# A one-hot table lookup on TensorE: one fp32 matmul, or an fp32r matmul on a table split into high and low parts

**Profile.** The page is one execution under the profiler, slowest core; times in us unless marked ns, Lnnn a source line. Parts: engine busy times, 40 slices in busy tenths (PEclk is TensorE's granted clock), DMA queues, the critical chain, the costliest instruction groups (busy, mean ns, idle before and its releaser), DMA issues.

```text
span 252.4 us, 3013 instructions
## 1 busy us (share of the span) xinstructions
PE 232.3 (92%) x1236; PEld 82.2 (33%) x1236; DVE 168.2 (67%) x160; ACT 15.3 (6%) x24; POOL 102.2 (40%) x110
## 2 busy tenths in 40 slices
PE   0689999999999969999998799999959999999995
PEld 0233333333333323333332333333323333333441
DVE  0978608787787848787887487887783788870000
ACT  2000100000000000000000000000000000000032
POOL 5788777777777777777774000000000000000000
PEclk9999999999999999999999999999997999999999
DMA  6999229995111111111110000000000000000000
GB/s 178 298 329 390 75 49 273 384 373 147 27 29 26 26 26 28 26 26 26 29 26 21 0 3 1 0 3 0 0 0 3 0 0 3 0 0 0 0 3 0
DMA packets 9314, 17.83 MB, mean 71 GB/s; under 512 B 2787, under 2 KB 3431, under 8 KB 9301
## 3 DMA queue, kind: packets, MB, share of 16 engines
q1 hardware_dynamic: 5972, 14.23, 17.3%
q0 software_dynamic: 3328, 3.41, 5.5%
HBM read 17.63 MB, written 0.00 MB: 70 GB/s over the span
## 4 chain that ended last, share of the span: by engine, by line
PE 89%; DVE 4%; issue 3%; DMA 2%; SPq 1%; ACT 1%; DVEq 0%
PE bil L324 44%; PE z_ps L338 24%; PE t_ps L292 9%; PE bil L356 4%; PE t_ps L304 3%; DVE prod L264 3%; PE bil L376 3%; DMA late<-tbl_dram 2%; PE bil L370 1%; DVE late L270 1%; SPq L186 0%; ACT prod L230 0%; ACT x_t L222 0%; PE t_ps L384 0%; SPq L181 0%
## 5 line engine op out<-in xcount | busy, mean ns | idle before, releaser
L264 DVE TENSOR_TENSOR prod<-bil,x_t 128x1024 f32<-128x1024 f32 x128 | 148.2, 1217 | 50.4 <-PE bil L324 50.4
L324 PE MATMUL bil<-x_t,k_sb 64*128 64x512 f32 x512 | 122.4, 609 | 0.0
L171 POOL DMA_INDIRECT x_rows<-tbl_dram,ids_sb x104 | 101.6, 977 | 32.6 <-issue 31.4
L338 PE MATMUL z_ps<-prod,pick 128*32 128x512 f32 x512 | 62.6, 607 | 7.4 <-DVE late L270 7.4
L324 PEld LDWEIGHTS bil<-x_t,k_sb 64*128 64x128 f32 x512 | 46.0, 187 | 68.9 <-issue 46.4
L292 PE MATMUL t_ps<-k_sb,late 125*64 125x512 f32 x96 | 23.0, 635 | 9.0 <-DMA late<-tbl_dram 8.3
L338 PEld LDWEIGHTS z_ps<-prod,pick 128*32 128x32 f32 x512 | 13.7, 109 | 50.9 <-DVE prod L264 27.3
L250 DVE TENSOR_SCALAR k_sb<-late,hot_row 125x1024 f32<-125x1024 int32 x24 | 17.2, 749 | 7.3 <-DMA late<-ids_hot_dram 5.0
L222 ACT ACTIVATE x_t<-t_ps 128x512 f32<-128x512 f32 x16 | 9.6, 598 | 188.4 <-PE t_ps L304 156.8
L292 PEld LDWEIGHTS t_ps<-k_sb,late 125*64 125x64 f32 x96 | 7.8, 146 | 23.3 <-issue 19.7
L356 PE MATMUL bil<-late 128*128 128x512 f32 x24 | 10.8, 601 | 0.0
(11 more groups left out here) (13 smaller groups left out, 2.7 us busy)
## 6 DMA issues: line engine op xcount, KB each, us to landing
k_sb<-kpairs_dram SPq DMA_DIRECT2D x16, 512.0 KB, 11.5
x_rows<-tbl_dram,ids_sb POOLq DMA_INDIRECT x104, 2.4
late<-ids_hot_dram SPq DMA_DIRECT2D x3, 512.0 KB, 6.4
late<-tbl_dram SPq DMA_DIRECT2D x6, 224.0 KB
late<-dense_rows_dram SPq DMA_DIRECT2D x4, 256.0 KB, 8.7
late<-w_dram SPq DMA_DIRECT2D x4, 256.0 KB
w_sb<-w_dram SPq DMA_DIRECT2D x4, 128.0 KB
late<-tbl_dram SPq DMA_DIRECT2D x6, 26.0 KB
```

Of the source, the lines that this page charges most:

```text
L171: nc.gpsimd.indirect_dma_start(x_rows[:, n % X_SLOTS, c, half * EMB:(half + 1) * EMB], None, tables[2 * k + half], bass.IndirectOffsetOnAx ...
L264: nc.vector.tensor_tensor(prod[:, g % PROD_SLOTS, :, :], bil[:, g % BIL_SLOTS, :, :], x, MULT).then_inc(prod_done, 1)
L324: last = nc.tensor.matmul(bil[:, g % BIL_SLOTS, t, :], k_sb[rows, g // CHUNK, g % CHUNK * P:(g % CHUNK + 1) * P], x_t[rows, moving, :], st ...
L338: last = nc.tensor.matmul(z_ps[strip * STRIP:(strip + 1) * STRIP, :], pick[:, STRIP - 2 - 2 * s:2 * STRIP - 2 - 2 * s], prod[:, g % PROD_S ...
```

**Old kernel.**

| what | us |
|---|---|
| time, median of 3 runs | 255.15 (254.9 to 257.34) |
| the profiled execution | 254.19 |
| its span | 252.4 |
| TensorE busy | 232.3 (92%), weight loads 82.2 |
| VectorE busy | 168.2 (67%) |
| ScalarE busy | 15.3 (6%) |
| GpSimd busy | 102.2 (40%) |
| mean granted TensorE clock | 0.993 of full speed |

**Computes.**

```python
e = jnp.stack([tbl_0[ids[:, 0]], tbl_1[ids[:, 1]], ..., tbl_31[ids[:, 31]]], axis=1)   # 512 x 32 x 64
p = e[:, row_idx, :]          # row_idx, col_idx: the 496 pairs i < j
q = e[:, col_idx, :]
z = jnp.einsum('bpe,fpe,bpf->bp', p, kernel, q)
h = jnp.concatenate([z, dense_ctx], axis=1)
h = jnp.maximum(h @ W_top1 + b_top1, 0.0)
h = jnp.maximum(h @ W_top2 + b_top2, 0.0)
y = h @ W_top3                # 512 x 1
```

**Modification.** The lookups' operands become fp32r. Each table is split: ScalarE copies it, rounded to fp32r, into `hot_split` (the high part), and VectorE writes the fp32 table minus that (the low part) beside it. A matmul now holds 128 columns of the table, 64 high and 64 low, so the two features no longer lie side by side in the array, and each fills a PSUM tensor of its own (`t_ps` and `z_ps`). After a couple's 16 matmuls, ScalarE copies the low halves from PSUM to SBUF and VectorE adds them to the high halves, into `x_t`. The one-hots, before in the last 8 slots of `k_sb`, get memory that overlaps `k_last`, so 4 chunks of `k` instead of 8 are loaded before the lookups end. VectorE's order in the first steps changes with it.

```diff
--- before.py
+++ after.py
@@ -3,9 +3,11 @@
 from contextlib import ExitStack
 
 F32 = mybir.dt.float32
+F32R = mybir.dt.float32r
 I32 = mybir.dt.int32
 MULT = mybir.AluOpType.mult
 ADD = mybir.AluOpType.add
+SUB = mybir.AluOpType.subtract
 IS_EQUAL = mybir.AluOpType.is_equal
 NOT_EQUAL = mybir.AluOpType.not_equal
 COPY = mybir.ActivationFunctionType.Copy
@@ -59,7 +61,8 @@
 PROD_SLOTS = 8
 BIL_SLOTS = 3
 HOT_SLOTS = 8
-HOT_AT = CHUNKS - HOT_SLOTS
+TABLE_SLOTS = 4
+K_FIRST = 4
 WEIGHTS_AT = 10
 
 
@@ -95,7 +98,14 @@
         hot_row = sb("hot_row", [P, HOT_CHUNKS])
         ident = sb("ident", [P, P])
         x_t = sb("x_t", [P, COUPLES, BATCH])
-        k_sb = sb("k_sb", [P, CHUNKS, CHUNK * P])
+
+        lookups = ExitStack()
+        one_hot = lookups.enter_context(nc.sbuf_tensor("one_hot", [P, HOT_SLOTS, 2, BATCH], F32R))
+        hot_split = lookups.enter_context(nc.sbuf_tensor("hot_split", [P, TABLE_SLOTS, HOT_CHUNKS, 2, EMB], F32R))
+        lookups.close()
+        k_last = sb("k_last", [P, CHUNKS - K_FIRST, CHUNK * P])
+        k_first = sb("k_first", [P, K_FIRST, CHUNK * P])
+        hot_low_sb = sb("hot_low_sb", [EMB, 2, BATCH])
         prod = sb("prod", [P, PROD_SLOTS, 2, BATCH])
         pick = sb("pick", [P, 2 * STRIP - 2])
         late = sb("late", [P, 3, BLOCKS, BATCH])
@@ -109,11 +119,12 @@
         y_sb = sb("y_sb", [P, P])
 
 
-
         early = late[:, :, :, :].rearrange("p a b n -> p (a b) n")
         hot_ids = early[:, 0:2 * len(HOT), :].bitcast(I32)
         hot_table = early[:, 2 * len(HOT):4 * len(HOT), :].rearrange("p f (c e) -> p f c e", e=EMB)
-        one_hot = k_sb[:, HOT_AT:CHUNKS, :].rearrange("p s (f b) -> p s f b", f=2)
+
+        def k_chunk(q):
+            return k_first[:, q, :] if q < K_FIRST else k_last[:, q - K_FIRST, :]
 
         h2_t = prod[:, 0, :, :]
         h1_t = prod[:, 1:3, :, :].rearrange("p a b n -> p (a b) n")
@@ -121,6 +132,8 @@
         bil = ctx.enter_context(nc.psum_tensor("bil", [P, BIL_SLOTS, 2, BATCH], F32))
         z_ps = ctx.enter_context(nc.psum_tensor("z_ps", [P, BATCH], F32))
         t_ps = ctx.enter_context(nc.psum_tensor("t_ps", [P, BATCH], F32))
+
+        hot_bank = (t_ps, z_ps)
 
         ids_in = sem("ids_in")
         dense_in = [sem(f"dense_in{g}") for g in range(BLOCKS)]
@@ -133,7 +146,11 @@
         rows_numbered = sem("rows_numbered")
         hot_ids_in = [sem(f"hot_ids_in{n}") for n in range(len(HOT))]
         hot_table_in = [sem(f"hot_table_in{n}") for n in range(len(HOT))]
+        hot_high = sem("hot_high")
+        hot_low = sem("hot_low")
         hot_made = sem("hot_made")
+        hot_copied = sem("hot_copied")
+        hot_added = sem("hot_added")
         hot_used = sem("hot_used")
         x_made = sem("x_made")
         x_ready = sem("x_ready")
@@ -187,23 +204,23 @@
                                      rows[first:last, :, :]).then_inc(hot_table_in[n], 16)
 
             def load_k(q):
-                sp.dma_start(k_sb[:, q, :], kpairs[q, :, :]).then_inc(k_in[q], 16)
+                sp.dma_start(k_chunk(q), kpairs[q, :, :]).then_inc(k_in[q], 16)
 
             load_hot(0)
             load_hot(1)
             load_k(0)
             load_hot(2)
-            for q in range(1, HOT_AT):
+            for q in range(1, K_FIRST):
                 load_k(q)
 
             sp.wait_ge(hot_used, HOT_CHUNKS * len(HOT))
-            for q in range(HOT_AT, CHUNKS):
+            for q in range(K_FIRST, CHUNKS):
                 load_k(q)
-                if q < HOT_AT + BLOCKS:
-                    g = q - HOT_AT
+                if K_FIRST + 2 <= q < K_FIRST + 2 + BLOCKS:
+                    g = q - K_FIRST - 2
                     sp.dma_start(dense_sb[:, g, :], dense_rows[:, g, :]).then_inc(dense_in[g], 16)
-                else:
-                    g = q - HOT_AT - BLOCKS
+                elif q >= K_FIRST + 2 + BLOCKS and q < K_FIRST + 2 + 2 * BLOCKS:
+                    g = q - K_FIRST - 2 - BLOCKS
                     sp.dma_start(w1_sb[:, g, :], w1[:, g, :]).then_inc(weights_in, 16)
                     sp.dma_start(w2_sb[:, g, :], w2[:, g, :]).then_inc(weights_in, 16)
             for dst, src in ((b1_sb[:, :], b1), (b2_sb[:, :], b2), (w3_sb[:, :, :], w3)):
@@ -214,12 +231,28 @@
 
         @block.scalar
         def _(act):
+            def split_table(f):
+                act.wait_ge(hot_table_in[f // 2], 64)
+                if f >= TABLE_SLOTS:
+                    act.wait_ge(hot_used, HOT_CHUNKS * ((f - TABLE_SLOTS) // 2 + 1))
+                nc.scalar.activation(hot_split[0:HOT_PARTS, f % TABLE_SLOTS, :, 0, :], hot_table[0:HOT_PARTS, f, :, :],
+                                     COPY).then_inc(hot_high, 1)
+
+            for f in range(TABLE_SLOTS):
+                split_table(f)
             for c in range(COUPLES):
                 if c in HOT:
-                    act.wait_ge(hot_used, HOT_CHUNKS * (HOT.index(c) + 1))
+                    n = HOT.index(c)
+                    act.wait_ge(hot_used, HOT_CHUNKS * (n + 1))
+                    if n >= 1:
+                        act.wait_ge(hot_added, 2 * n)
+                    for h in range(2):
+                        nc.scalar.activation(hot_low_sb[:, h, :], hot_bank[h][EMB:P, :], COPY).then_inc(hot_copied, 1)
+                    for f in range(TABLE_SLOTS + 2 * n, min(TABLE_SLOTS + 2 * n + 2, 2 * len(HOT))):
+                        split_table(f)
                 else:
                     act.wait_ge(x_made, GATHERED.index(c) + 1)
-                nc.scalar.activation(x_t[:, c, :], t_ps[:, :], COPY).then_inc(x_ready, 1)
+                    nc.scalar.activation(x_t[:, c, :], t_ps[:, :], COPY).then_inc(x_ready, 1)
             act.wait_ge(weights_in, 16 * (2 * BLOCKS + 3))
             for n in range(H1T):
                 act.wait_ge(h1_sum, n + 1)
@@ -240,16 +273,28 @@
             nc.vector.memset(pick[0:EMB, STRIP - 2:STRIP - 1], 1.0)
             nc.vector.memset(pick[EMB:P, STRIP - 1:STRIP], 1.0).then_inc(pick_ready, 1)
 
-            def match(n):
+            def match(n, first, last):
 
                 dve.wait_ge(hot_ids_in[n], 16)
-                for c in range(HOT_CHUNKS):
+                for c in range(first, last):
                     made = n * HOT_CHUNKS + c
                     if made >= HOT_SLOTS:
                         dve.wait_ge(hot_used, made - HOT_SLOTS + 1)
                     nc.vector.tensor_scalar(one_hot[0:HOT_PARTS, made % HOT_SLOTS, :, :],
                                             hot_ids[0:HOT_PARTS, 2 * n:2 * n + 2, :],
                                             hot_row[0:HOT_PARTS, c:c + 1], None, IS_EQUAL).then_inc(hot_made, 1)
+
+            def split_table(f):
+                dve.wait_ge(hot_high, f + 1)
+                high = hot_split[0:HOT_PARTS, f % TABLE_SLOTS, :, 0, :].bitcast(F32)
+                nc.vector.tensor_tensor(hot_split[0:HOT_PARTS, f % TABLE_SLOTS, :, 1, :],
+                                        hot_table[0:HOT_PARTS, f, :, :], high, SUB).then_inc(hot_low, 1)
+
+            def add_hot(n):
+                for h in range(2):
+                    dve.wait_ge(hot_copied, 2 * n + h + 1)
+                    nc.vector.tensor_tensor(x_t[h * EMB:(h + 1) * EMB, HOT[n], :], hot_bank[h][0:EMB, :],
+                                            hot_low_sb[:, h, :], ADD).then_inc(hot_added, 1)
 
             def multiply(g):
                 c, m = STEPS[g]
@@ -270,9 +315,25 @@
                 nc.vector.tensor_tensor(z_t[:, g, :], z_ps[:, :], dense_sb[:, g, :], ADD).then_inc(z_copied, 1)
 
             dve.wait_ge(rows_numbered, 1)
-            for n in range(len(HOT)):
-                match(n)
-            for g in range(NSTEPS):
+            match(0, 0, 4)
+            split_table(0)
+            split_table(1)
+            match(0, 4, HOT_CHUNKS)
+            match(1, 0, 2)
+            add_hot(0)
+            split_table(2)
+            split_table(3)
+            match(1, 2, HOT_CHUNKS)
+            match(2, 0, 2)
+            add_hot(1)
+            multiply(0)
+            multiply(1)
+            split_table(4)
+            split_table(5)
+            match(2, 2, HOT_CHUNKS)
+            multiply(2)
+            add_hot(2)
+            for g in range(3, NSTEPS):
                 if g % (GROUP * BLOCK_GROUPS) == 2 * GROUP and g > 2 * GROUP:
                     finish_block(g // (GROUP * BLOCK_GROUPS) - 1)
                 multiply(g)
@@ -280,26 +341,35 @@
 
         @block.tensor
         def _(pe):
+            def wait_for_couple(c):
+                if c in HOT:
+                    pe.wait_ge(hot_added, 2 * HOT.index(c) + 2)
+                else:
+                    pe.wait_ge(x_ready, GATHERED.index(c) + 1)
+
             def look_up(c):
                 n = HOT.index(c)
-                pe.wait_ge(hot_table_in[n], 64)
+                pe.wait_ge(hot_low, 2 * n + 2)
                 if c >= 1:
-                    pe.wait_ge(x_ready, c)
+                    wait_for_couple(c - 1)
```

(13 more changed lines are left out.)

**Predicted.** The prediction took TensorE to bound the kernel before, with VectorE pacing the changed lookups: 255.15 + 0.3 for a later step 6 + 0.8 for hand-overs and perhaps a slower clock = 256.3 us, range 253.4 to 260.5.

**Outcome.**

| | before | after |
|---|---|---|
| time, median of 4 runs | 255.03 us (254.43 to 257.34) | 261.15 us (260.6 to 262.55) |
| profiled execution, its span | 254.19, 252.4 | 262.55, 260.7 |
| mean granted TensorE clock | 0.993 | 0.967 (0.967 to 0.974 in the four runs) |
| TensorE busy | 232.3 us (92%) | 231.0 us (89%) |
| VectorE busy | 168.2 us | 175.3 us |

The account below looks back on a forecast made before the run.

Parts of the forecast that it names:

- What bounds the lookups: In the lookups: TensorE bounds them before, at 0.88 us a round; afterwards it waits for VectorE's 24 comparisons (18 us) and more.
- The price of an fp32r matmul: In the lookups: an estimated 0.45 us for a round of two matmuls, half of 0.88.
- The walk along VectorE's new order: From the lookups to step 6: couple 1 added at 25.1 us, step 4 at 37.4, step 6 ending some 0.3 us later.
- The clock: After TensorE's new gaps: perhaps a slower clock, together with hand-overs between three engines 0.8 us more.
- The two dear cases: In the lookups: fp32r matmuls as slow as fp32, some 18 us more; fp32r comparisons at half rate, up to 9 us.

**Why the prediction was wrong.**

**The main cause.** TensorE's clock. (A couple is two features looked up together, in 8 rounds of two matmuls each; the hot couples are 0, 1 and 3, and the steps are those of the pairs.) The change makes the lookups wait on short operations of ScalarE and VectorE. TensorE stands idle meanwhile, 3.4 us between couples 0 and 1, and it is then granted half its clock: couple 1's 16 matmuls took 6.7 us (0.43 us each but for the last three) where they took 4.8 at full clock, and the three steps behind it 4.5 us in place of 2.8. Keeping TensorE busy with 12 matmuls whose results nobody reads, ahead of couples 0, 1 and 2, with nothing else changed, brought the changed kernel from 261.15 to 254.91 us. The same treatment won 2.0 us in the kernel before (255.26 to 253.27), whose first lookup also starts at half clock. So of the 6.1 us that the change cost (255.03 to 261.15), some 4.5 are the clock's, and 1.6 are left between the two kernels when both are kept busy.

**What bounds the lookups (right at full clock only).** The prediction had TensorE bound the lookups before and VectorE pace them afterwards. With the clock held up, the last four rounds of couple 1 come about 0.65 us apart, waiting for VectorE's comparisons (16.4 us busy for 24, so 0.68 each); TensorE's own round takes 0.46. In the changed kernel itself all but the last rounds of couple 1 took 0.85 us, TensorE's own pace at half clock.

**The price of an fp32r matmul (right at full clock only).** It was estimated at 0.45 us for two of 512 columns; they take 0.23 us each at full clock, 0.43 at half. The Trainium skill, "TensorE: Matmul & The Clock Gate", section "Wait — 56ns, not 53.3ns?", has 215.7 ns between starts of 512-column matmuls at 2.4 GHz and 426.7 ns at 1.2 GHz; the traces agree to within about 0.02 us at either level.

**The walk along VectorE's new order (right at full clock only).** The prediction added up VectorE's operations in their new order. This walk put couple 1's addition at 25.1 us and the start of step 4 at 37.4, 0.3 us behind the kernel before. In the changed kernel kept busy by the 12 extra matmuls these were 25.1 and 37.44 us. In the changed kernel itself they were 29.9 and 43.68: the walk priced every TensorE operation at full clock. Its parts held: an addition 0.68 us, a subtraction 0.60 to 0.65 (0.6 was estimated).

**The clock (the step that failed).** "With hand-overs between three engines and perhaps a slower clock after TensorE's new gaps I add another 0.8 us." That term was mis-sized: the clock alone took some 4.5 us more from the changed kernel than from the one before. The same walk had TensorE idle for 3.6 us between couples 0 and 1, and 2.5 us behind couple 1. The prediction saw those gaps and priced no matmul behind them at half clock. The trace of the kernel before had the sign in it: its first lookup took 8.8 us, its second 7.1, and around 187 us it idled 2.8 us and then was granted half its clock from about 189 us (a line of its timeline, with the idle time in brackets, and TensorE over a stretch):

```profile
188.62 2.98 PE L338 MATMUL z_ps<-prod,pick 128*32 128x512 f32 x16 [2.83 <-DVE late L270]
...
189.00:193.00 4.00, 4.00 (x20) 0.57 0.02 4
```

The section "HAM oscillation — how this bites in real kernels" of the same page of the Trainium skill tells of a kernel whose waits on DMA, some 3 to 5 us each, send the clock down again and again. The traces here agree on the mechanism; their idle stretches ahead of a fall are of 3.4 us, and in some executions of 2.0 to 2.8 us.

**The two dear cases (both priced too low).** The prediction's bad cases were an fp32r matmul as slow as one in fp32, for some 18 us, and fp32r comparisons at half rate, for up to 9 us. Neither came: a comparison took 0.75 us as before. But 24 rounds at 1.8 us are 43 us of TensorE against 21 before, and 24 comparisons at half rate are 18 us more of VectorE, the engine that was to pace the lookups.

**What is left without the clock.** With both kernels kept busy, the changed one took 254.91 us and the one before 253.27. Their intervals, as ratios to the kernel before, just touch (0.9964 to 1.0052 and 0.9912 to 0.9964), so about 1.6 us of loss are likely and not certain. Step 4 starts 1.3 us later in the changed one (37.44 against 36.13). That part is the hand-overs: with the subtractions moved earlier on VectorE as well, the changed kernel kept busy took 253.37 us, and its step 4 started at 35.09. So the change with both remedies is level with the kernel before kept busy, and no better.

**Chain or clock?** They aren't independent. The subtractions moved earlier, with no extra matmul, took the time to 255.47 us, 5.7 us less, where the same move is worth 1.5 us with the clock held up. At step 4 it is 5.5 us against 2.35. So 3 to 4 us of that came through the clock. Keeping TensorE busy only ahead of the first lookup left 257.78 us, with couple 1 at half clock again after the idle 3.4 us; only in the gaps behind couples 0 and 1, 256.13 us. The hand-overs make the idle time, the clock makes it dear.

**The second dip.** Of the 8.3 us between the two profiled spans, 6.7 lie ahead of the end of step 6 (39.80 and 46.52 us). The other 1.6 us fit a stretch at half clock from about 98.8 to 102.2 us, behind 2.04 us of idle TensorE. The kernel before had the same idle stretch ahead of 91.33 us and kept its clock (a line of the timeline before; then, after, one of the chain of waits and TensorE over a stretch):

```profile
91.33 1.92 PE L338 MATMUL z_ps<-prod,pick 128*32 128x512 f32 x16 [2.04 <-DVE late L270]
...
98.06 2.94 PE z_ps L408 x16
...
98.00:102.00 4.00, 3.94 (x20) 0.60 0.13 28
```

This dip isn't the change's. All eight profiled executions, of the two kernels and of the six variants, have three idle stretches in the same places, of 2.04, 2.56 and 2.83 us; each was followed by half clock in four of the eight, and from the end of step 6 to the end an execution takes 212.6 us with one such dip and 214.2 to 214.3 with two. The kernel before was itself 2 us slower in 14 of 46 executions, at a mean granted clock of 0.987 in place of 0.993. What decides it in one execution wasn't tried.

**What to carry to other kernels.**

Idle time of TensorE is not free even where another engine is the bound: price the matmuls behind a new gap of 2 to 3.5 us, the lengths seen here, at half clock as well, and see if the sum still holds. Before a matmul is made shorter, walk the order of the engines that feed it; if TensorE only waits longer, as here, nothing is gained. A cheap test is to fill the gaps with matmuls that nobody reads: what comes back is the clock's share. Where in the kernel it came back is read from the trace, not from the time alone.

**What the runs showed of the hardware that was not expected.**

- The granted clock's column can hide a slow stretch at the start. In the changed kernel's trace it reads 1.00 up to about 20 us, while couple 0's matmuls start every 0.43 us until 16.8 us, the pace of half clock:

```profile
14.00:16.00 2.00, 2.00 (x7) 1.00 1.06 266
```

 Kept busy, the same kernel has the same 1.00 with 13 records in 3 us:

```profile
11.00:14.00 3.00, 3.00 (x13) 1.00 1.01 339
```

 Durations and counts are to be read beside it.

- The clock came back late: couple 1 ran back to back from 21.16 us, and its matmuls fell to 0.23 us only from about 27.1 us on, 5.9 us later.

- Times of one kernel cluster by the mean granted clock. With the subtractions moved earlier, four runs at 0.993 took 253.5 to 254.0 us, three at 0.987 took 255.5 to 255.7 and three at 0.973 took 257.6 to 258.5, with nothing changed between them. The same idle stretch of TensorE (2.04, 2.56 or 2.83 us) was followed by half clock in some executions and not in others, at some 1.6 us each.
